# A lookup select in two halves, moved ahead of and between the rotation multiplies

## The chip, the cores and the metric

The kernel runs on the 8 cores of one Trainium2 chip. The metric is the device time of the slowest core in microseconds. Engines are TensorE (PE in the rows, PEld its weight loads), VectorE (DVE), ScalarE (ACT), GpSimd (POOL) and SyncE (SP).

## The reference, cut to what matters

Two layers, each an attention and a feed-forward block, combined as `x + attention * silu(ffn)`. Layer 0 has 16 heads with causal softmax over 512 tokens per batch entry and a mixture of experts. Layer 1 has 16 heads with a rotation of half of the columns of a query, and a feed-forward whose weights are looked up in a table of 16 values:

```python
def _ghost_linear(x, idx, lut):
    w = lut[idx]
    return jnp.einsum('bsh,oh->bso', x, w)
gate = _ghost_linear(x, gate_idx, lut)
up = _ghost_linear(x, up_idx, lut)
h = jax.nn.silu(gate) * up
return _ghost_linear(h, down_idx, lut)
```

The softmax of a head is `softmax(where(causal, q @ k.T * scale, -1e30)) @ v`, and the rotation of a pair of columns is `(even * c - odd * s, odd * c + even * s)`.

## The kernel before

**The lookup.** The kernel makes the looked-up weights itself, ahead of their use in layer 1's feed-forward, in 16 chunks of 288 columns that are strewn over the program: chunk 0 at the start, 1 to 5 in the heads of layer 0, 6 to 8 among the experts, 9 between the layers, 10 to 15 in the heads of layer 1. A chunk has these steps, each on its engine:

- `lut_prepare` (VectorE, lines 273 to 285): copies the indices to bytes and makes a mask from each of their bits.
- `lut_leaves` (GpSimd, L294) and `lut_leaves_scalar` (ScalarE, L303): eight leaves; a leaf takes one of two neighbouring table values by bit 0. In layer 0 and among the experts GpSimd makes all eight; in the heads of layer 1 it makes four and ScalarE the other four. Each leaf raises `leaves_done`.
- `lut_select` (VectorE, L317): three levels of a predicated copy. Level 1 (`FIRST_LEVEL`) takes 4 of 8 leaves by bit 1 in one instruction over 128x1152 elements, the wide level; level 2 is 128x576, level 3 128x288 (`LATER_LEVELS`). It waits for all eight leaves and six steps of preparing (`bits_done`), and each level waits for the one before (`level_done`).
- `lut_high` (ScalarE, L328) rounds the result, `lut_low` (GpSimd, L336) takes the rest.

**The heads.** `heads` handles 8 pairs of heads, h = 2p and 2p + 1, with each engine's program written out by hand; the order on an engine is that of the text, and semaphores tie engines together. At an even head VectorE's part (from L986 on) takes the maxima of all score tiles but the widest (`maxes`, L959), the reciprocal of the sums of the head before (`invert`, L966), then `turns(p + 1)`, then the widest tile's maximum, and then the wide select of chunk `chunk_of[p - 1]`. At an odd head it does the outputs (L980), in layer 0 the low parts of folded weights (L393 to L399), the later selects of that chunk and the preparing of the next one's bits.

`turns` rotates the next pair's queries, in layer 0 its keys as well. For each of them VectorE multiplies TensorE's result by the sines (L944) and by the cosines (L945) and shuffles neighbours (L947). In layer 0 GpSimd then adds the two into the query tiles QE, QO or the key tiles KE, KO (L1038); in layer 1, where only queries turn in the loop, VectorE adds them (L953). TensorE computes queries, values and transposes (L830), and only then the keys, so there is time between the two multiplies of layer 0. ScalarE takes the exponentials (L886), copies transposed probabilities (L895), and in layer 1, right behind the last exponential of an odd head, makes its four leaves. GpSimd in a pair turns (layer 0), subtracts for the outputs (L1042), does `lut_low` and makes its leaves.

**The experts.** In `experts` VectorE does per expert low halves (L1270, L1299), the gated multiply (L1294) and the scaling (L1285), while GpSimd takes low halves of weights (L1140). The wide select of chunks 6 to 8 stands at the end of experts 1, 3 and 5, the later ones an expert later.

## Time and profile before

| what | value |
|---|---|
| median of 3 runs | 426.58 us (424.97 to 426.89) |
| the profiled execution | 426.02 us, span of its slowest core 424.2 us |
| TensorE busy | 350.1 us, 83% |
| VectorE busy | 287.7 us, 68% |
| ScalarE busy | 224.0 us, 53% |
| GpSimd busy | 180.9 us, 43% |
| wide select, 16 times | 30.2 us in all |

All rows below are of that execution's slowest core, and their times run from the start of its span. The heads of layer 0 lie at some 30 to 181 us, the experts to 280, the part between the layers to 317, the heads of layer 1 to 400, and the last feed-forward after that. A row in order of time has the start, the duration, the engine, the line, the operation with its output and inputs, their shapes, and how many instructions are merged in it; in brackets stands how long the engine was idle before it and what ended that.

### The profile page before, as it was taken

The numbers are of one execution on the slowest core, as the hardware profiler recorded it, in microseconds if no ns is written. First come the engines' busy times: TensorE is split into PE (matmuls) and PEld (weight loads), VectorE is DVE, ScalarE is ACT, GpSimd is POOL, SyncE is SP. The second block draws the span as 40 slices with busy tenths as digits, with TensorE's granted clock in tenths as the row PEclk, the third lists the DMA queues.
The fourth block names the chain that finished last, engine by engine and source line by source line (L and its number), as shares of the span: only waits on it lengthen the run. The fifth ranks groups of instructions, "written<-read, shape, count | busy, mean of one in ns | idle before, by whom it ended". The sixth has DMA issues, their size and how long they took to land. (4 is left out here: it accounts for less than half of the span.)

```text
span 424.2 us, 5933 instructions; the slowest of 8 cores (417.2 to 424.2 us)
## 1 busy us (share of the span) xinstructions
PE 350.1 (83%) x1772; PEld 252.9 (60%) x1772; DVE 287.7 (68%) x620; ACT 224.0 (53%) x568; POOL 180.9 (43%) x202
## 2 busy tenths in 40 slices
PE   4754696997978988889999999959776997887695
PEld 3633374655645655468778887746554755554495
DVE  2733886589887796211998988759955788887341
ACT  3351355565574566533827364444462778887530
POOL 1604422456967764340979694140300223444200
PEclk9866977999988888888888888767896999998999
DMA  6331100330342110142373827004400011110000
GB/s 181 97 94 45 44 19 15 74 88 3 100 95 94 40 38 4 39 109 93 127 211 121 201 67 193 1 2 152 158 3 0 8 33 27 29 26 14 13 3 25
DMA packets 17128, 28.48 MB, mean 67 GB/s; under 512 B 3172, under 2 KB 9664, under 8 KB 16968
## 3 DMA queue, kind: packets, MB, share of 16 engines
q1 hardware_dynamic: 15080, 26.04, 21.5%
q10 hardware_dynamic: 2016, 2.07, 1.9%
q8 instruction: 14, 0.23, 0.2%
q14 instruction: 18, 0.15, 0.1%
HBM read 27.78 MB, written 0.32 MB: 66 GB/s over the span
## 5 line engine op out<-in xcount | busy, mean ns | idle before, releaser
L294 POOL TENSOR_SCALAR all_lut_leaf<-all_lut_bit,all_lut_steps,all_lut_table 128x288 f32<-128x288 int32 x104 | 67.5, 663 | 57.7 <-DVE all_lut_bits L285 56.7
L886 ACT ACTIVATE hd_probs<-hd_s_ps,hd_negmax 128x128 f32<-128x128 f32 (+2 forms) x96 | 51.7, 544 | 53.2 <-DVE hd_negmax L959 52.7
L959 DVE TENSOR_REDUCE hd_negmax<-hd_s_ps 128x1 f32<-128x128 f32 (+2 forms) x96 | 45.1, 502 | 17.4 <-PE hd_s_ps L814 14.1
L317 DVE COPY_PREDICATED all_lut_leaf<-all_lut_bits,all_lut_leaf 128x1152 f32<-128x1152 uint8 (+2 forms) x48 | 51.6, 1075 | 6.3 <-POOL all_lut_leaf L294 4.4
L830 PE MATMUL hd_t_ps<-all_identity,hd_probs 128*128 128x128 f32 x256 | 43.4, 297 | 13.4 <-ACT hd_probsT L895 12.7
L830 PEld LDWEIGHTS hd_t_ps<-all_identity,hd_probs 128*128 128x128 f32 x256 | 31.3, 151 | 29.0 <-issue 21.6
L336 POOL TENSOR_TENSOR all_lut_weights_lo<-all_lut_leaf,all_lut_weights_hi 128x288 fp32r<-128x288 f32 x16 | 13.2, 823 | 62.3 <-ACT all_lut_weights_hi L328 62.3
L895 ACT ACTIVATE hd_probsT<-hd_t_ps 128x128 f32<-128x128 f32 (+1 forms) x64 | 26.0, 430 | 24.3 <-PE hd_t_ps L830 24.0
L812 PE MATMUL hd_s_ps<-at0i_KE,hd_QE 128*128 128x128 f32 (+3 forms) x64 | 28.7, 565 | 8.6 <-POOL at0i_KO L1038 5.4
L1038 POOL TENSOR_TENSOR hd_QE<-all_gate,hd_RS 64x512 f32<-64x512 f32 x8 | 10.2, 1276 | 43.2 <-DVE hd_RS L947 42.4
L1042 POOL TENSOR_TENSOR head_outputs<-head_outputs_unsplit,head_outputs 128x512 fp32r<-128x512 f32 (+1 forms) x14 | 15.6, 1117 | 21.3 <-ACT head_outputs L901 21.0
L944 DVE TENSOR_TENSOR hd_RS<-hd_fold_ps,at0i_sin 128x512 f32<-128x512 f32 x16 | 11.0, 687 | 19.6 <-PE hd_fold_ps L79 19.6
L1270 DVE SCALAR_TENSOR_TENSOR moe_UL<-moe_up_ps,moe_b_up,moe_UH 128x512 fp32r<-128x512 f32 x16 | 11.2, 740 | 18.9 <-ACT moe_UH L1222 18.9
L812 PE MATMUL hd_s_ps<-at0i_KO,hd_QO 128*128 128x128 f32 (+3 forms) x64 | 23.5, 477 | 0.0
L812 PE MATMUL hd_s_ps<-at_KO,hd_QO 128*128 128x256 f32 (+1 forms) x32 | 14.4, 534 | 10.0 <-ACT hd_probs L886 10.0
L838 PE MATMUL hd_o_ps<-hd_probsT,at0i_V 128*64 128x512 f32 (+3 forms) x128 | 20.9, 473 | 1.4 <-ACT hd_probsT L895 1.4
L812 PEld LDWEIGHTS hd_s_ps<-at0i_KE,hd_QE 128*128 128x128 f32 x64 | 13.5, 252 | 12.2 <-issue 11.0
L886 ACT ACTIVATION_READ_ACCUMULATOR hd_probs<-hd_s_ps,hd_negmax 128x1 f32 x96 | 19.1, 199 | 0.0
L1140 POOL TENSOR_TENSOR moe_lo_up<-at_moe_raw_up,moe_hi_up 128x512 fp32r<-128x512 f32 x8 | 11.2, 1395 | 16.7 <-ACT moe_hi_up L1216 16.7
L838 PEld LDWEIGHTS hd_o_ps<-hd_probsT,at0i_V 128*64 128x64 f32 x128 | 9.0, 146 | 14.0 <-issue 10.8
L812 PE MATMUL hd_s_ps<-at_KE,hd_QE 128*128 128x256 f32 (+1 forms) x32 | 13.8, 514 | 4.2 <-DVE hd_QO L953 2.3
L328 ACT ACTIVATE all_lut_weights_hi<-all_lut_leaf 128x288 fp32r<-128x288 f32 x16 | 7.1, 441 | 18.9 <-DVE all_lut_leaf L317 18.6
(307 smaller groups left out, 1006.0 us busy)
## 6 DMA issues: line engine op xcount, KB each, us to landing
weights_to_fold<-in_fold SPq DMA_DIRECT2D x8, 640.0 KB, 4.6
at0i_stage_fold<-in_fold SPq DMA_DIRECT2D x8, 448.0 KB, 5.1
at_moe_raw_up<-in_w_up SPq DMA_DIRECT2D x8, 256.0 KB, 4.3
at_moe_raw_gate<-in_w_gate SPq DMA_DIRECT2D x8, 256.0 KB, 4.9
at_moe_raw_down<-in_w_down SPq DMA_DIRECT2D x8, 256.0 KB, 4.5
all_lut_index<-in_index ACTq DMA_DIRECT2D x14, 144.0 KB, 3.6
head_outputs_unsplit<-inv_sums SPq DMA_DIRECT2D x14, 128.0 KB, 3.8
at0i_stage_plain<-in_plain SPq DMA_DIRECT2D x8, 192.0 KB, 5.0
```

Of the source, the lines that this page charges most:

```text
L294: nc.gpsimd.tensor_scalar(g["leaf"][:, i, :], g["bit0"][:], g["steps"][:, i:i + 1], g["table"][:, 2 * i:2 * i + 1], ALU.mult, ALU.add).the ...
L317: nc.vector.copy_predicated(at[:, :, 0, :], mask, at[:, :, gap, :]).then_inc(lut.level_done, 1)
L336: nc.gpsimd.tensor_tensor(g["LL"][:, cols], g["leaf"][:, 0, :], plain(g["LH"][:, cols]), ALU.subtract).then_inc(lut.lo, 1)
L812: nc.tensor.matmul(out, q[:, p % 2, i * P:(i + 1) * P], kk[:, p % st.kbuf, 0:SEES[i] * P], start=True, stop=False)
L830: mm = nc.tensor.transpose(t_ps[i % 2][:, j * P:(j + 1) * P], PR[:, h % BACK, starts[i] + j, :], ident[:])
L838: mm = nc.tensor.matmul(o_ps[e * LAT:(e + 1) * LAT, FIRST[j] * P:NQ], st.V[:, j, :], PT[:, e, j, FIRST[j] * P:NQ], start=j == 0, stop=j == ...
L886: nc.scalar.activation(PR[:, h % BACK, starts[i]:starts[i + 1], :], score(h, i).rearrange("p (j n) -> p j n", j=SEES[i]), ACT.Exp, bias=NM ...
L895: nc.scalar.activation(PT[:, h % 2, 0:SEES[i], i * P:(i + 1) * P], t_ps[i % 2][:, 0:SEES[i] * P].rearrange("p (j n) -> p j n", j=SEES[i]), ...
L959: nc.vector.tensor_reduce(NM[:, h % BACK, i:i + 1], score(h, i), AX.X, ALU.max, negate=True).then_inc(s.max_done, 1)
L1042: nc.gpsimd.tensor_tensor(st.outs.lo[:, p, :], scaled(p), plain(st.outs.hi[:, p, :]), ALU.subtract).then_inc(s.o_lo, 1)
L1140: nc.gpsimd.tensor_tensor(lo[n][:, e % 2], raw[n][:, e % 2], plain(hi[n][:, e % 2]), ALU.subtract).then_inc(w_lo[n], 1)
L1270: ins = V.scalar_tensor_tensor(out=UL[:, e % 2, m, :], in0=ups[e % 2][:, m, :], scalar=b_up[:, e, m:m + 1], in1=plain(UH[:, e % 2, m, :]), ...
```

## The change

`SELECTS` lists four steps where there were three levels: the wide level becomes two instructions over two pairs of leaves each, then come levels 2 and 3. All places that ask for the wide level get both halves, and `level_done` counts to four a chunk. In the heads the halves move. In layer 0 both stand in `turns`, behind the queries' shuffle and ahead of the keys' multiplies. In layer 1 the first half stands at the head of `turns`, ahead of the queries' multiplies, and the second stays behind the widest tile's maximum. The last pair has no turns, so both halves of its chunk stay in the old place.

```diff
-FIRST_LEVEL, LATER_LEVELS = range(1, 2), range(2, LUT_BITS)
+SELECTS = ((1, slice(0, 2)), (1, slice(2, 4)), (2, slice(0, 2)), (3, slice(0, 1)))
+FIRST_HALF, SECOND_HALF, FIRST_LEVEL, LATER_LEVELS, ALL_LEVELS = range(0, 1), range(1, 2), range(0, 2), range(2, 4), range(0, 4)
...
-def lut_select(nc, dve, g, lut, chunk, levels=range(1, LUT_BITS)):
-
-    leaf, bits = g["leaf"], g["bits"]
+def lut_select(nc, dve, g, lut, chunk, steps=ALL_LEVELS):
+
+    leaf, bits, count = g["leaf"], g["bits"], len(SELECTS)
     dve.wait_ge(lut.leaves_done, LUT_HALF * (chunk + 1))
     dve.wait_ge(lut.bits_done, 6 * (chunk + 1))
-    for level in levels:
+    for step in steps:
+        level, part = SELECTS[step]
         pairs, gap = LUT_HALF >> level, 1 << (level - 1)
         at = leaf[:].rearrange("p (n two) c -> p n two c", n=pairs)
-        mask = bits[:, level, :].unsqueeze(1).to_broadcast([P, pairs, LUT_CHUNK])
-        wait(dve, lut.level_done, 3 * chunk + level - 1)
-        nc.vector.copy_predicated(at[:, :, 0, :], mask, at[:, :, gap, :]).then_inc(lut.level_done, 1)
+        mask = bits[:, level, :].unsqueeze(1).to_broadcast([P, part.stop - part.start, LUT_CHUNK])
+        wait(dve, lut.level_done, count * chunk + (step if level > 1 else 0))
+        nc.vector.copy_predicated(at[:, part, 0, :], mask, at[:, part, gap, :]).then_inc(lut.level_done, 1)
...
             def turns(p):
 
+                if layer == 1 and p - 2 in chunk_of:
+                    lut_select(nc, dve, g, lut, chunk_of[p - 2], FIRST_HALF)
                 for i, kind in enumerate(KINDS_ROPED):
+                    if kind == "key" and p - 2 in chunk_of:
+                        lut_select(nc, dve, g, lut, chunk_of[p - 2], FIRST_LEVEL)
                     r = NK * p + i
...
                 if e == 0 and p - 1 in chunk_of:
-                    lut_select(nc, dve, g, lut, chunk_of[p - 1], FIRST_LEVEL)
+                    placed = () if p + 1 == PAIRS else (FIRST_LEVEL if layer == 0 else FIRST_HALF)
+                    if len(placed) < len(FIRST_LEVEL):
+                        lut_select(nc, dve, g, lut, chunk_of[p - 1], FIRST_LEVEL[len(placed):])
```

VectorE at an even head of layer 0, before. The `all_lut_leaf` rows are selects, with 4, 2 or 1 times 288 columns, the `hd_RS` and `all_gate` rows the rotation (queries, then keys), and `hd_negmax` the maxima.

```order
L944 TENSOR_TENSOR hd_RS<-hd_fold_ps,at0i_sin 128x512
L945 TENSOR_TENSOR all_gate<-hd_fold_ps,at0i_cos 128x512
L947 STREAM_SHUFFLE hd_RS<-hd_RS 128x512
L944 TENSOR_TENSOR hd_RS<-hd_fold_ps,at0i_sin 128x512
L945 TENSOR_TENSOR all_gate<-hd_fold_ps,at0i_cos 128x512
L947 STREAM_SHUFFLE hd_RS<-hd_RS 128x512
L959 TENSOR_REDUCE hd_negmax<-hd_s_ps 128x1
L317 COPY_PREDICATED all_lut_leaf<-all_lut_bits,all_lut_leaf 128x4x288
L959 TENSOR_REDUCE hd_negmax<-hd_s_ps 128x1 x3
```

The same place of VectorE's program after the change:

```order
L950 TENSOR_TENSOR hd_RS<-hd_fold_ps,at0i_sin 128x512
L951 TENSOR_TENSOR all_gate<-hd_fold_ps,at0i_cos 128x512
L953 STREAM_SHUFFLE hd_RS<-hd_RS 128x512
L319 COPY_PREDICATED all_lut_leaf<-all_lut_bits,all_lut_leaf 128x2x288 x2
L950 TENSOR_TENSOR hd_RS<-hd_fold_ps,at0i_sin 128x512
L951 TENSOR_TENSOR all_gate<-hd_fold_ps,at0i_cos 128x512
L953 STREAM_SHUFFLE hd_RS<-hd_RS 128x512
L965 TENSOR_REDUCE hd_negmax<-hd_s_ps 128x1 x4
```

Both halves now stand between the two rotations, and the four maxima follow each other. This holds for four pairs.

VectorE at an even head of layer 1, before:

```order
L966 RECIPROCAL hd_inv_sums<-hd_sums 128x2
L944 TENSOR_TENSOR hd_RS<-hd_pj_ps,loaded_ahead 128x256
L945 TENSOR_TENSOR all_gate<-hd_pj_ps,loaded_ahead 128x256
L947 STREAM_SHUFFLE hd_RS<-hd_RS 128x256
L953 TENSOR_TENSOR hd_QE<-all_gate,hd_RS 64x256
L953 TENSOR_TENSOR hd_QO<-all_gate,hd_RS 64x256
L959 TENSOR_REDUCE hd_negmax<-hd_s_ps 128x1
L317 COPY_PREDICATED all_lut_leaf<-all_lut_bits,all_lut_leaf 128x4x288
L959 TENSOR_REDUCE hd_negmax<-hd_s_ps 128x1
```

The same place of VectorE's program after the change:

```order
L972 RECIPROCAL hd_inv_sums<-hd_sums 128x2
L319 COPY_PREDICATED all_lut_leaf<-all_lut_bits,all_lut_leaf 128x2x288
L950 TENSOR_TENSOR hd_RS<-hd_pj_ps,loaded_ahead 128x256
L951 TENSOR_TENSOR all_gate<-hd_pj_ps,loaded_ahead 128x256
L953 STREAM_SHUFFLE hd_RS<-hd_RS 128x256
L959 TENSOR_TENSOR hd_QE<-all_gate,hd_RS 64x256
L959 TENSOR_TENSOR hd_QO<-all_gate,hd_RS 64x256
L965 TENSOR_REDUCE hd_negmax<-hd_s_ps 128x1
L319 COPY_PREDICATED all_lut_leaf<-all_lut_bits,all_lut_leaf 128x2x288
L965 TENSOR_REDUCE hd_negmax<-hd_s_ps 128x1
```

One half moved ahead of the rotation, the other stands where the wide select stood. This holds for five pairs.

## Rows read from the trace of the kernel before

**Rows 1.** Busy us (x instructions) by engine in two stages; then clock, DMA.
```profile
core 2: us, PE busy (x) PEld busy (x) DVE busy (x) ACT busy (x) POOL busy (x), PEclk, DMA share, GB/s
220.00:260.00 40.00, 40.00 (x154) 33.23 (x153) 37.11 (x51) 21.50 (x37) 31.99 (x29) 0.81 0.51 136
340.00:380.00 40.00, 32.37 (x220) 22.27 (x218) 35.05 (x91) 31.69 (x88) 15.38 (x23) 1.00 0.13 31
```
**Rows 2.** VectorE in order of time, two pairs of layer 0.
```profile
111.87 0.69 DVE L944 TENSOR_TENSOR hd_RS<-hd_fold_ps,at0i_sin 128x512 f32<-128x512 f32 x1 [1.80 <-PE hd_fold_ps L79]
...
114.30 2.50 DVE L317 COPY_PREDICATED all_lut_leaf<-all_lut_bits,all_lut_leaf 128x1152 f32<-128x1152 uint8 x1
...
147.54 0.69 DVE L944 TENSOR_TENSOR hd_RS<-hd_fold_ps,at0i_sin 128x512 f32<-128x512 f32 x1 [2.95 <-PE hd_fold_ps L79]
...
149.97 2.17 DVE L317 COPY_PREDICATED all_lut_leaf<-all_lut_bits,all_lut_leaf 128x1152 f32<-128x1152 uint8 x1
```
**Rows 3.** GpSimd in order of time, the same two pairs.
```profile
106.70 4.52 POOL L294 TENSOR_SCALAR all_lut_leaf<-all_lut_bit,all_lut_steps,all_lut_table 128x288 f32<-128x288 int32 x8 [0.20 <-DVE all_lut_bits L285]
111.49 1.27 POOL L1038 TENSOR_TENSOR hd_QE<-all_gate,hd_RS 64x512 f32<-64x512 f32 x1 [0.26 <-POOL all_lut_leaf L294]
...
114.23 1.26 POOL L1038 TENSOR_TENSOR at0i_KE<-all_gate,hd_RS 64x512 f32<-64x512 f32 x1
115.57 2.32 POOL L1038 TENSOR_TENSOR at0i_KO<-all_gate,hd_RS 64x512 f32<-64x512 f32 x1
...
141.08 4.52 POOL L294 TENSOR_SCALAR all_lut_leaf<-all_lut_bit,all_lut_steps,all_lut_table 128x288 f32<-128x288 int32 x8 [0.20 <-DVE all_lut_bits L285]
```
**Rows 4.** ScalarE in order of time: the first exponential behind a wide select.
```profile
117.34 0.37 ACT L886 ACTIVATE hd_probs<-hd_s_ps,hd_negmax 128x128 f32<-128x128 f32 x1 [2.15 <-DVE hd_negmax L959]
...
152.68 0.37 ACT L886 ACTIVATE hd_probs<-hd_s_ps,hd_negmax 128x128 f32<-128x128 f32 x1 [1.81 <-DVE hd_negmax L959]
```
**Rows 5.** TensorE in order of time: the transposes that wait for ScalarE's copies.
```profile
120.08 1.70 PE L830 MATMUL hd_t_ps<-all_identity,hd_probs 128*128 128x128 f32 x7 [2.68 <-ACT hd_probsT L895]
...
154.59 1.12 PE L830 MATMUL hd_t_ps<-all_identity,hd_probs 128*128 128x128 f32 x7 [1.49 <-ACT hd_probsT L895]
```
**Rows 6.** Groups by shape, VectorE, layer 1: count | busy us, mean ns | idle.
```profile
L317 DVE COPY_PREDICATED all_lut_leaf<-all_lut_bits,all_lut_leaf 128x1152 f32<-128x1152 uint8 x5 | 7.2, 1431 | 0.0
L317 DVE COPY_PREDICATED all_lut_leaf<-all_lut_bits,all_lut_leaf 128x576 f32<-128x576 uint8 x5 | 4.0, 798 | 0.0
```
**Rows 7.** Experts, in order of time: VectorE, then GpSimd, then TensorE.
```profile
254.16 3.38 DVE L1294 TENSOR_TENSOR moe_G<-moe_UP,all_gate 128x512 f32<-128x512 f32 x2
...
258.90 2.33 DVE L1299 TENSOR_TENSOR moe_GL<-moe_G,moe_GH 128x512 fp32r<-128x512 f32 x2
...
255.25 1.73 POOL L1140 TENSOR_TENSOR moe_lo_gate<-at_moe_raw_gate,moe_hi_gate 128x512 fp32r<-128x512 f32 x1
...
260.79 0.51 PE L77 MATMUL moe_down_ps<-moe_GH,moe_hi_down 128*128 128x512 f32 x1
```
**Rows 8.** VectorE in order of time, layer 1: one period, and the last select.
```profile
352.55 0.17 DVE L966 RECIPROCAL hd_inv_sums<-hd_sums 128x2 f32<-128x2 f32 x1 [0.44 <-ACT hd_probs L886]
...
357.18 0.17 DVE L966 RECIPROCAL hd_inv_sums<-hd_sums 128x2 f32<-128x2 f32 x1 [0.51 <-ACT hd_probs L886]
357.26 0.42 DVE L944 TENSOR_TENSOR hd_RS<-hd_pj_ps,loaded_ahead 128x256 f32<-128x256 f32 x1
...
359.26 0.68 DVE L959 TENSOR_REDUCE hd_negmax<-hd_s_ps 128x1 f32<-128x512 f32 x1
...
362.23 0.17 DVE L966 RECIPROCAL hd_inv_sums<-hd_sums 128x2 f32<-128x2 f32 x1 [0.44 <-ACT hd_probs L886]
...
388.29 1.46 DVE L317 COPY_PREDICATED all_lut_leaf<-all_lut_bits,all_lut_leaf 128x1152 f32<-128x1152 uint8 x1 [1.30 <-ACT all_lut_leaf L303]
```
**Rows 9.** ScalarE in order of time, the same period of layer 1.
```profile
357.04 2.17 ACT L303 ACTIVATE all_lut_leaf<-all_lut_bit,all_lut_table,all_lut_steps 128x288 f32<-128x288 int32 x4
...
361.41 0.70 ACT L886 ACTIVATE hd_probs<-hd_s_ps,hd_negmax 128x512 f32<-128x512 f32 x1
```
**Rows 10.** GpSimd in order of time, the same period of layer 1.
```profile
360.85 1.00 POOL L1042 TENSOR_TENSOR head_outputs<-head_outputs_unsplit,head_outputs 128x256 fp32r<-128x256 f32 x1 [2.70 <-ACT head_outputs L901]
```

More of the change, by code:

```diff
@@ L304, in lut_leaves_scalar @@
                              scale=g["steps"][:, i:i + 1]).then_inc(lut.leaves_done, 1)
-def lut_select(nc, dve, g, lut, chunk, levels=range(1, LUT_BITS)):
-    leaf, bits = g["leaf"], g["bits"]
+def lut_select(nc, dve, g, lut, chunk, steps=ALL_LEVELS):
+    leaf, bits, count = g["leaf"], g["bits"], len(SELECTS)
     dve.wait_ge(lut.leaves_done, LUT_HALF * (chunk + 1))
     dve.wait_ge(lut.bits_done, 6 * (chunk + 1))
-    for level in levels:
+    for step in steps:
+        level, part = SELECTS[step]
         pairs, gap = LUT_HALF >> level, 1 << (level - 1)
         at = leaf[:].rearrange("p (n two) c -> p n two c", n=pairs)
-        mask = bits[:, level, :].unsqueeze(1).to_broadcast([P, pairs, LUT_CHUNK])
-        wait(dve, lut.level_done, 3 * chunk + level - 1)
-        nc.vector.copy_predicated(at[:, :, 0, :], mask, at[:, :, gap, :]).then_inc(lut.level_done, 1)
-    if chunk == LUT_CHUNKS - 1 and LUT_BITS - 1 in levels:
-        dve.wait_ge(lut.level_done, 3 * LUT_CHUNKS)
+        mask = bits[:, level, :].unsqueeze(1).to_broadcast([P, part.stop - part.start, LUT_CHUNK])
+        wait(dve, lut.level_done, count * chunk + (step if level > 1 else 0))
+        nc.vector.copy_predicated(at[:, part, 0, :], mask, at[:, part, gap, :]).then_inc(lut.level_done, 1)
+    if chunk == LUT_CHUNKS - 1 and count - 1 in steps:
+        dve.wait_ge(lut.level_done, count * LUT_CHUNKS)
         nc.vector.copy_predicated(leaf[:, 0, LUT_CHUNK - D:], bits[:, 0, LUT_CHUNK - D:], g["zero"][:].to_broadcast([P, D])).then_inc(lut.zeroed, 1)
 def lut_high(nc, act, a, g, lut, chunk):
-    act.wait_ge(lut.level_done, 3 * (chunk + 1))
+    act.wait_ge(lut.level_done, len(SELECTS) * (chunk + 1))
     if chunk == LUT_CHUNKS - 1:
```

## The prediction

> **What bounds the kernel now.** I read the busy time by stage first. In the experts' stage TensorE is busy for all of its 40 us, in the heads of layer 1 for 32.4 of 40, while there VectorE is busy for 35.1 [rows 1]. So a few tenths on VectorE among the experts can hide, and in layer 1 they cannot unless a wait covers them. The change touches nothing but VectorE's order, so next I read VectorE in order of time in both head stages, and beside it the engines that it waits for or that wait for it.
>
> In layer 0 a pair of heads goes like this: VectorE turns the queries, stands idle until TensorE has the keys (1.80 us in one pair, 2.95 in another), turns the keys, takes the widest score tile's maximum, and then runs the wide select, 2.50 and 2.17 us [rows 2]. ScalarE waits behind that select for the next head's maximum: 2.15 and 1.81 us idle [rows 4]. TensorE in turn waits for ScalarE's copies, 2.68 and 1.49 us [rows 5]. This happens in four pairs that the change alters (the two others: selects of 2.16 and 2.15 us, idle time of 1.80 on ScalarE in both, stalls of 2.34 and 1.20 on TensorE); in them the select is on the path, and its length too has a cause: with nothing beside it the same select takes 1.43 us, the half as wide one 0.80 [rows 6]. At 114.30 GpSimd's key addition has just begun (114.23, 1.26 us); the select ends at 116.80, which is 1.3 after that addition's end at 115.49; GpSimd's next addition, begun at 115.57, takes 2.32 in place of 1.27 and ends at 117.89, 1.09 after the select [rows 2, 3]. The two engines took turns, an instruction each.
>
> In layer 1 the period of a pair is 9.68 us (reciprocals at 352.55 and 362.23) and has two parts in series. ScalarE: exponentials, four lookup leaves (357.04 to 359.21), copies, two exponentials. VectorE: reciprocal at 362.23, then output, later selects, preparing bits, maxima, and so on to the next period's exponentials [rows 8, 9]. What VectorE does between its reciprocals at 357.18 and 362.23 (rotation, maximum, wide select, maximum) has only the 0.44 idle before the second as cover [rows 8]; and ScalarE takes the maximum that ends at 359.94 only at 361.41, 1.47 later [rows 8, 9].
>
> **Layer 0: both halves into the idle stretch.** They leave the place behind the maximum and go between the rotations, in four pairs. They wait there for GpSimd's eight leaves, which end at 111.22 in the pair of 111.87 (106.70 + 4.52) and at 145.60 in that of 147.54 [rows 3]. GpSimd begins the queries' addition 0.26 after its leaves [rows 3]; VectorE needs one signal only, and I let it come first, 0.03 after them. Queued behind the half on VectorE are the other half, the key multiplies and the maximum, and ScalarE's exponential waits for the maximum. No row shows two selects in sequence with GpSimd waiting, so I bound this. The lower bound is that the halves go straight on, 1.5 us in all (2 x 0.80 less the overlap of starts). The upper is that GpSimd comes between. The nearest row is that of two multiplies among the experts: 3.38 us for two, where a multiply of as many columns takes 0.69 [rows 2], with GpSimd's instruction of 255.25 stretched to 1.73 across them [rows 7]. I take the upper: half to 112.0, addition to 113.1 (the 1.09 of above), half to 113.85. Key multiplies that began at 111.87 begin 2.0 later. In the other pair it is 145.63, 146.4, 147.5, 148.2 against 147.54, so 0.7 later. ScalarE gets the widest tile's maximum that much later, so what it gains is its idle time less the delay: 2.15 - 2.0 = 0.15 and 1.81 - 0.7 = 1.1. The other two pairs, read in the same way, give 0.75 and 0.9. Sum: **2.9 us gained**, where 8.98 us of long selects (2.16, 2.50, 2.15, 2.17) have left the tail. Each gain is below TensorE's stall in its pair [rows 5], so nothing else cuts it. With the lower bound the delays are 0.05, 0.9, 0 and 0, the gains 1.75, 1.25, 1.8 and 1.8, cut by TensorE's stalls of 1.20 and 1.49 in the last two: 5.7 us.
>
> The long selects above show the turns: 2.50 us with an addition just begun, 1.43 without [rows 2, 3, 6]. The Trainium skill has a rule for them that speaks against splitting (SBUF — State Buffer, "Who interferes with whom"): VectorE with two SBUF inputs and a GpSimd instruction that reads SBUF exclude each other for a whole instruction, and whoever issued first has the port. By that rule, and the trace agrees with it so far, each boundary between two halves is a place where a waiting GpSimd instruction goes in, which gives the 2.9; without it the halves run on and give the 5.7.
>
> **Layer 1: the first half ahead of the rotation.** The order moves it in front of the multiplies of the queries in five pairs. A half's wait is not for its own four leaves but for all eight, and the last four are ScalarE's. In the profile they run from 357.04 to 359.21, right behind the exponential that the reciprocal at 357.18 waited for [rows 8, 9]. The old place never waited for them, but for the last pair, which has no rotation: there the select stands 1.30 us until ScalarE's leaf [rows 8]. So VectorE, which went on at 357.26, now stands until 359.24. Behind it are queued the rotation, the two query additions and the maximum. Step by step: half to 360.0; rotation to the maximum's end keeps its length, 357.26 to 359.94, so to 362.6; second half to 363.35; maximum of the next head to 363.7; reciprocal at 363.7 in place of 362.23. ScalarE's exponential goes to 362.7 from 361.41, ends 0.8 later and does not hold the reciprocal longer. The period grows by **1.5 us**; the idle of 1.98 added and 0.05 for splitting are covered by 0.5 of idle and seams. A floor comes from ScalarE's side alone: 1.98 + 0.76 - 1.47 = 1.3. Further, GpSimd's output subtraction starts 1.64 after the leaves' end (360.85 against 359.21) and takes some 0.75, so it meets the first query addition, which now falls at 361.2 and reads two tiles in SBUF [rows 9, 10]. That costs up to 0.4, in the four pairs that have that subtraction; not at all if these two do not exclude each other. I take 0.35. Layer 1: 5 x 1.5 + 4 x 0.35 = **8.9 us lost**; between 6.45 (5 x 1.29) and 10.
>
> **The splits elsewhere.** Among the experts there are three. GpSimd's next subtraction comes between the halves, so the select ends 1.1 later, but then the multiplies of 254.16, which stood behind GpSimd anyway, start almost where they did and end 0.3 later. The first of the two low halves of 258.90, with TensorE using it at 260.79, has hardly any room in the last of the three [rows 7]; the first two chunks have over 1 us. 0.3 us. At the start, between the layers, and in the last pair of each layer the halves follow each other in the old place: 2 x 0.80 - 1.43 = 0.17 each before the overlap, 0.1 after it. Whether these four are on the path I leave open and count them, 0.4.
>
> **Sum.** -2.9 + 8.9 + 0.3 + 0.4 = +6.7 us. Against the profiled execution's own time of 426.02 (span 424.2 and 1.8 around it) that is 432.7; the median of the runs lies 0.56 above that execution, so I say 433.0, half-way.
>
> **Rivals.** (a) *Straight on*: in layer 0 GpSimd does not get between two halves. For it: its instruction is issued 0.24 after the half starts, and no row shows a case with selects. Against: the multiplies of 254.16 [rows 7]. Layer 0 gives 5.7, experts nothing: 426.02 - 5.7 + 8.9 + 0.4 + 0.3 = 429.9. (b) *Nothing back in layer 0*: the keys' delay reaches TensorE (its fold waits for the key multiplies) and eats the 2.9. For it: the pair with a delay of 2.0. Against: the pair with 2.95 idle [rows 2]. 436. (c) *No slower*: (a) together with layer 1 at its floor of 6.45 and no meeting with GpSimd: -5.7 + 6.45 + 0.4 = +1.2, 427.5. (d) *Faster*: the idle stretch before the keys swallows the whole select, and TensorE and ScalarE move up by all of it. Place: the four pairs; price: -8.98. It decides once layer 1's bill is below 6.85, since 2.13 us (0.5%) is about what a measurement of this kernel can tell from no change; at the floor the time is 426.02 - 8.98 + 6.45 + 0.4 = 423.9. Against it: TensorE's stalls in those pairs sum to 7.7, and the leaves' end at 111.22 leaves 0.65 us of 1.80 [rows 2, 3]. (e) That the change doesn't do what it says: the text speaks of one select between the multiplies of layer 0; in the order both halves stand there, and in layer 1 one half stands ahead of them. It is done as costed here.
>
> **Chances.** Forecast 0.62 (its own range 431 to 435.5), (a) 0.18, (b) 0.08, (c) 0.07, (d) 0.05. The range of 429.0 to 436.5 takes in the forecast, (a) and (b) with the bounds of layer 1 and leaves out (c) and (d). Slower by over 0.5% takes the forecast, (b) and nearly all of (a): 0.84; within 0.5%, (c) and the rest of (a): 0.10; faster 0.06.
>
> **What would show it.** In layer 1: an idle stretch of some 2 us on VectorE ahead of the first half, ended by ScalarE's leaves, five times, and a period of 11.2 to 11.6 us in place of 9.68; if the wait is there and the period is the old one, the loop was not what I took it for. In layer 0: ScalarE's waits of 2.15 and 1.81 for the next head's maximum gone or under 0.3; the two halves 2.6 us from the first's start to the second's end, with a GpSimd addition of about 2 us across them; under (a) 1.5 us. Key multiplies later by 0.7 to 2.0. Among the experts TensorE still busy throughout. What makes the prediction wrong is above all layer 1: it carries more than the whole sum.

## The result

The changed kernel takes **431.78 us** (median of 4 runs, 430.19 to 432.18) against 426.02 for the kernel before (4 runs, 424.97 to 426.89): the ratio is 1.0144 with an interval of 1.0109 to 1.0179, so it is slower. A program on all eight cores has a second, slower state in some of its executions, so every median and ratio here and below is of the runs outside it. The profiled execution took 432.0 us with a span of 430.2, 6.0 more than the span of before. The prediction was 433.0 with a range of 429.0 to 436.5.

Reading marks in order of time from both traces gives the budget. Marks are the starts of VectorE's reciprocals and of the first outputs behind a head stage; the last column is what the prediction's working gives for that stretch.

| stretch | before | after | difference | predicted |
|---|---|---|---|---|
| up to the pairs of layer 0 that change | 92.42 | 91.61 | -0.8 | 0.1 |
| four pairs of layer 0 | 65.82 | 63.01 | -2.8 | -2.9 |
| the last pair of layer 0 | 22.27 | 22.85 | +0.6 | 0.1 |
| experts | 97.03 | 98.47 | +1.4 | +0.3 |
| from the experts to layer 1's pairs | 60.33 | 60.22 | -0.1 | 0.1 |
| five pairs of layer 1 | 48.35 | 56.01 | **+7.7** | **+8.9** |
| the rest | 38.0 | 38.0 | 0.0 | 0.1 |
| span | 424.2 | 430.2 | +6.0 | +6.7 |

The first stretch varies by 3 us from profile to profile (90.4 to 93.5 over all runs below), so its -0.8 is not the change's. The busy time of the engines in the changed kernel's page of the profile, as share of the span and with instructions:

```profile
PE 343.3 (80%) x1772; PEld 244.1 (57%) x1772; DVE 294.0 (68%) x636; ACT 223.7 (52%) x568; POOL 177.9 (41%) x202
```

VectorE has 6.3 us more than before (287.7), and TensorE 6.8 less (350.1), with the same work: it ran at a higher granted clock (a mean of 0.908 over the span for 0.862, between its two levels of 2.4 and 1.2 GHz). VectorE's 6.3 is close to the 6.0 us, but it does not lie where the time was lost: 2.7 of it are in the four pairs of layer 0, which became 2.8 shorter, 2.3 among the experts, and only 0.8 in the five pairs of layer 1, which became 7.7 longer (busy 42.19 and 42.97 us there).

**Layer 1.** VectorE in order of time, one period of the changed kernel, which answers to [rows 8]:

```profile
358.40 0.17 DVE L972 RECIPROCAL hd_inv_sums<-hd_sums 128x2 f32<-128x2 f32 x1 [0.51 <-ACT hd_probs L888]
360.47 0.80 DVE L319 COPY_PREDICATED all_lut_leaf<-all_lut_bits,all_lut_leaf 128x576 f32<-128x576 uint8 x1 [1.90 <-ACT all_lut_leaf L304]
361.16 0.41 DVE L950 TENSOR_TENSOR hd_RS<-hd_pj_ps,loaded_ahead 128x256 f32<-128x256 f32 x1
...
362.36 0.72 DVE L959 TENSOR_TENSOR hd_QE<-all_gate,hd_RS 64x256 f32<-64x256 f32 x1
363.11 0.42 DVE L959 TENSOR_TENSOR hd_QO<-all_gate,hd_RS 64x256 f32<-64x256 f32 x1
363.45 0.68 DVE L965 TENSOR_REDUCE hd_negmax<-hd_s_ps 128x1 f32<-128x512 f32 x1
364.05 0.78 DVE L319 COPY_PREDICATED all_lut_leaf<-all_lut_bits,all_lut_leaf 128x576 f32<-128x576 uint8 x1
364.74 0.40 DVE L965 TENSOR_REDUCE hd_negmax<-hd_s_ps 128x1 f32<-128x256 f32 x1
365.06 0.15 DVE L972 RECIPROCAL hd_inv_sums<-hd_sums 128x2 f32<-128x2 f32 x1
...
369.66 0.17 DVE L972 RECIPROCAL hd_inv_sums<-hd_sums 128x2 f32<-128x2 f32 x1 [0.51 <-ACT hd_probs L888]
```

The wait of 1.90 us is where the prediction put it, ended by ScalarE's leaves, and the reciprocal at 365.06 has lost the idle time that it had ahead of it. From the first reciprocal to the second it takes 6.66 us in place of 5.05 (357.18 to 362.23 in [rows 8]), and from there to the next period 4.60 in place of 4.63. So the period is 11.26 in place of 9.68, 1.58 more, and the first one lost 1.34. ScalarE and GpSimd beside it, in order of time, ScalarE first, which answer to [rows 9, 10]:

```profile
358.26 2.17 ACT L304 ACTIVATE all_lut_leaf<-all_lut_bit,all_lut_table,all_lut_steps 128x288 f32<-128x288 int32 x4
...
364.16 0.69 ACT L888 ACTIVATE hd_probs<-hd_s_ps,hd_negmax 128x512 f32<-128x512 f32 x1 [1.42 <-DVE hd_negmax L965]
...
362.06 0.73 POOL L1050 TENSOR_TENSOR head_outputs<-head_outputs_unsplit,head_outputs 128x256 fp32r<-128x256 f32 x1 [2.70 <-ACT head_outputs L903]
```

ScalarE, which took the widest tile's maximum 1.47 us after it was ready, now waits 1.42 for it. GpSimd's subtraction of 362.06 meets the query addition of 362.36, which takes 0.72 where its twin takes 0.42: the collision is there and costs 0.30.

**Layer 0.** VectorE in order of time, one of the four pairs, as in [rows 2]:

```profile
109.71 2.57 DVE L319 COPY_PREDICATED all_lut_leaf<-all_lut_bits,all_lut_leaf 128x576 f32<-128x576 uint8 x2 [1.18 <-POOL all_lut_leaf L295]
112.17 0.68 DVE L950 TENSOR_TENSOR hd_RS<-hd_fold_ps,at0i_sin 128x512 f32<-128x512 f32 x1
...
113.98 1.67 DVE L965 TENSOR_REDUCE hd_negmax<-hd_s_ps 128x1 f32<-128x512 f32 x4
```

GpSimd, ScalarE and TensorE in the same pair, in that order, as in [rows 3 to 5]:

```profile
105.15 4.52 POOL L295 TENSOR_SCALAR all_lut_leaf<-all_lut_bit,all_lut_steps,all_lut_table 128x288 f32<-128x288 int32 x8 [0.20 <-DVE all_lut_bits L286]
109.93 1.68 POOL L1046 TENSOR_TENSOR hd_QE<-all_gate,hd_RS 64x512 f32<-64x512 f32 x1 [0.26 <-POOL all_lut_leaf L295]
111.68 1.68 POOL L1046 TENSOR_TENSOR hd_QO<-all_gate,hd_RS 64x512 f32<-64x512 f32 x1
...
114.69 0.69 ACT L888 ACTIVATE hd_probs<-hd_s_ps,hd_negmax 128x512 f32<-128x512 f32 x1 [2.35 <-DVE hd_negmax L965]
...
118.10 1.58 PE L832 MATMUL hd_t_ps<-all_identity,hd_probs 128*128 128x128 f32 x7 [1.39 <-ACT hd_probsT L897]
```

The halves begin 0.04 after the leaves, GpSimd's addition begins 0.22 after the first half and is stretched from 1.27 to 1.68 us, and the two halves need 2.57 in all. So GpSimd does get between them. The four maxima behind the keys now stand in one row with nothing between them, so ScalarE's wait for the next head's maximum is gone. Its wait has moved to the widest tile's maximum (2.35), and TensorE's stall is 1.39 where a row of before had 2.68.

**Experts.** Busy time by engine in the two stages of [rows 1], then the granted clock:

```profile
220.00:260.00 40.00, 35.85 (x144) 28.38 (x143) 37.16 (x51) 21.30 (x37) 30.97 (x29) 0.93 0.47 132
340.00:380.00 40.00, 28.88 (x194) 19.84 (x194) 31.98 (x87) 26.29 (x72) 12.71 (x20) 1.00 0.11 27
```

TensorE is no longer busy throughout: 35.85 us of 40, at a granted clock of 0.93, where before it was 40.00 at 0.81. VectorE is busy as much as before (37.16 and 37.11). In order of time VectorE's rows of one expert in the kernel before (which stand beside those of [rows 7] and are not among them) are these:

```profile
230.23 2.56 DVE L317 COPY_PREDICATED all_lut_leaf<-all_lut_bits,all_lut_leaf 128x1152 f32<-128x1152 uint8 x1 [0.97 <-POOL all_lut_leaf L294]
233.98 3.41 DVE L1294 TENSOR_TENSOR moe_G<-moe_UP,all_gate 128x512 f32<-128x512 f32 x2
238.74 2.34 DVE L1299 TENSOR_TENSOR moe_GL<-moe_G,moe_GH 128x512 fp32r<-128x512 f32 x2
...
250.39 2.56 DVE L317 COPY_PREDICATED all_lut_leaf<-all_lut_bits,all_lut_leaf 128x1152 f32<-128x1152 uint8 x1 [0.97 <-POOL all_lut_leaf L294]
```

and in the changed kernel:

```profile
228.28 3.69 DVE L319 COPY_PREDICATED all_lut_leaf<-all_lut_bits,all_lut_leaf 128x576 f32<-128x576 uint8 x2 [0.97 <-POOL all_lut_leaf L295]
233.18 3.41 DVE L1302 TENSOR_TENSOR moe_G<-moe_UP,all_gate 128x512 f32<-128x512 f32 x2
237.95 2.31 DVE L1307 TENSOR_TENSOR moe_GL<-moe_G,moe_GH 128x512 fp32r<-128x512 f32 x2
...
249.57 3.71 DVE L319 COPY_PREDICATED all_lut_leaf<-all_lut_bits,all_lut_leaf 128x576 f32<-128x576 uint8 x2 [0.97 <-POOL all_lut_leaf L295]
254.48 2.31 DVE L1302 TENSOR_TENSOR moe_G<-moe_UP,all_gate 128x512 f32<-128x512 f32 x2
258.16 2.32 DVE L1307 TENSOR_TENSOR moe_GL<-moe_G,moe_GH 128x512 fp32r<-128x512 f32 x2
```

The halves take 3.7 us in place of 2.56. In the second chunk of the stage the multiplies begin 4.90 after the select in place of 3.75, last as long as before, and the low halves come 9.67 after it in place of 8.51: nothing is absorbed. In the third the multiplies begin 4.91 after it in place of 3.77 but take 2.31 in place of 3.38, since only one GpSimd instruction (254.36) falls into them where before it was two (254.02 and 255.25), and the low halves come 8.59 after the select in place of 8.51: all but 0.1 is absorbed. The first goes like the second (9.58 in place of 8.47).

### The profile page after: what moved, and what is told of

It is laid out like the page before. It is cut to its first block and busy times, and to the rows that moved or that the text cites. A ratio compares the mean times of both kernels' runs of the same rounds, so it can differ in the third digit from the quotient of the medians.

```text
span 430.2 us, 5954 instructions; the slowest of 8 cores (426.7 to 430.2 us)
## 1 busy us (share of the span) xinstructions
PE 343.3 (80%) x1772; PEld 244.1 (57%) x1772; DVE 294.0 (68%) x636; ACT 223.7 (52%) x568; POOL 177.9 (41%) x202
## 5 line engine op out<-in xcount | busy, mean ns | idle before, releaser
L319 DVE COPY_PREDICATED all_lut_leaf<-all_lut_bits,all_lut_leaf 128x576 f32<-128x576 uint8 x64 | 58.1, 926 | 20.0 <-ACT all_lut_leaf L304 10.8
L832 PE MATMUL hd_t_ps<-all_identity,hd_probs 128*128 128x128 f32 x256 | 41.9, 289 | 12.0 <-ACT hd_probsT L897 11.6
L832 PEld LDWEIGHTS hd_t_ps<-all_identity,hd_probs 128*128 128x128 f32 x256 | 30.1, 147 | 27.1 <-issue 21.1
L814 PE MATMUL hd_s_ps<-at0i_KE,hd_QE 128*128 128x128 f32 (+3 forms) x64 | 27.1, 538 | 8.1 <-POOL at0i_KO L1046 4.8
L1046 POOL TENSOR_TENSOR hd_QE<-all_gate,hd_RS 64x512 f32<-64x512 f32 x8 | 11.9, 1486 | 41.9 <-DVE hd_RS L953 41.1
L1050 POOL TENSOR_TENSOR head_outputs<-head_outputs_unsplit,head_outputs 128x512 fp32r<-128x512 f32 (+1 forms) x14 | 15.0, 1071 | 22.9 <-ACT head_outputs L903 22.6
L814 PE MATMUL hd_s_ps<-at0i_KO,hd_QO 128*128 128x128 f32 (+3 forms) x64 | 22.0, 453 | 2.2 <-ACT hd_probs L888 2.2
L1243 ACT ACTIVATE moe_GH<-moe_G 128x512 fp32r<-128x512 f32 x16 | 9.6, 632 | 19.3 <-DVE moe_G L1302 19.3
L78 PE MATMUL moe_down_ps<-moe_GH,moe_hi_down 128*128 128x512 f32 x32 | 14.2, 443 | 4.2 <-DVE moe_GL L1307 4.2
```

The lines of the kernel that those rows point to most:

```text
L78: nc.tensor.matmul(out, w_hi, x_hi, start=first, stop=False)
L319: nc.vector.copy_predicated(at[:, part, 0, :], mask, at[:, part, gap, :]).then_inc(lut.level_done, 1)
L814: nc.tensor.matmul(out, q[:, p % 2, i * P:(i + 1) * P], kk[:, p % st.kbuf, 0:SEES[i] * P], start=True, stop=False)
L832: mm = nc.tensor.transpose(t_ps[i % 2][:, j * P:(j + 1) * P], PR[:, h % BACK, starts[i] + j, :], ident[:])
L1046: nc.gpsimd.tensor_tensor(dst, RM[rows, r % 2, 0:cols], RS[rows, r % 2, 0:cols], ALU.add).then_inc(s.rp_done, 1)
L1050: nc.gpsimd.tensor_tensor(st.outs.lo[:, p, :], scaled(p), plain(st.outs.hi[:, p, :]), ALU.subtract).then_inc(s.o_lo, 1)
```

## The experiments

**The theory** was that of the prediction, with the budget's sizes: layer 1's wait for ScalarE's leaves carries the loss (7.7 us); in layer 0 the placement gains and the boundary between the halves gives part of it back; a split costs wherever GpSimd has an instruction waiting. **The rival** was that the splits carry most of the loss, since they touch all 16 chunks, and that the wait in layer 1 is hidden. e1 to e4 ran on one chip, e5 to e8 on a second, e9 to e12 on a third, each group with its own runs of the kernel before. That kernel's median was 424.93, 430.09 and 430.19 us, so kernels of different groups are compared by their ratios. A ratio is not quite the quotient of the two medians; they differ by 0.7% in e2 and by about 0.2% at most in the others.

| | kernel | median us | ratio to before (95%) | 4 pairs, layer 0 | experts | 5 pairs, layer 1 |
|---|---|---|---|---|---|---|
| e1 | halves placed in layer 0 only | 427.24 | 1.0043 (1.0018 to 1.0069) | 62.9 | 98.1 | 48.0 |
| e2 | half placed in layer 1 only | 443.94 | 1.0381 (1.0321 to 1.0441) | 75.1 | 98.7 | 56.0 |
| e3 | split, nothing placed | 434.74 | 1.0213 (1.0173 to 1.0254) | 74.5 | 98.4 | 49.6 |
| e4 | no split, select placed in layer 0 | 420.21 | 0.9868 (0.9834 to 0.9902) | 61.0 | 95.7 | 48.3 |
| e5 | after, half behind the additions | 428.69 | 0.9974 (0.9937 to 1.001) | 63.0 | 99.8 | 48.2 |
| e6 | after, half waits for GpSimd only | 428.62 | 0.9967 (0.9939 to 0.9995) | 63.0 | 98.4 | 49.0 |
| e7 | before, split in the experts only | 433.21 | 1.0078 (1.0038 to 1.0118) | 67.3 | 99.8 | 48.4 |
| e8 | before, layer 1's wait only | 438.52 | 1.0211 (1.0164 to 1.0258) | 67.3 | 97.4 | 56.8 |
| e9 | the changed kernel again | 435.02 | 1.0094 (1.0071 to 1.0118) | 63.0 | 99.8 | 56.0 |
| e10 | e1 again | 427.88 | 0.9946 (0.9918 to 0.9974) | 63.0 | 99.8 | 48.8 |
| e11 | e4 again | 421.81 | 0.9800 (0.9739 to 0.986) | 60.9 | 96.3 | 49.8 |
| e12 | e5 again | 427.85 | 0.9966 (0.9926 to 1.0006) | 63.1 | 98.5 | 48.1 |

The three columns at the right are stretches of each profiled execution in us, between the marks of the budget above; before has 65.8, 97.0 and 48.4 there.

### The change in parts

e1 is the changed kernel without the half ahead of layer 1's rotation:

```diff
-                if layer == 1 and p - 2 in chunk_of:
-                    lut_select(nc, dve, g, lut, chunk_of[p - 2], FIRST_HALF)
...
-                    placed = () if p + 1 == PAIRS else (FIRST_LEVEL if layer == 0 else FIRST_HALF)
+                    placed = FIRST_LEVEL if layer == 0 and p + 1 < PAIRS else ()
```

> The changed kernel with its layer 0 part alone: both halves between the rotations in layer 0, both halves in the old place in layer 1. My theory (layer 1's wait for ScalarE's leaves carries the loss): the time is below before by what layer 0 gives back less the splits, 424 to 425 us. Rival (the loss comes from the splits or from layer 0): 427 or more.

e2 is the other part alone (the first cut), and e3 has the split with every half in the old place (the second):

```diff
-                    if kind == "key" and p - 2 in chunk_of:
-                        lut_select(nc, dve, g, lut, chunk_of[p - 2], FIRST_LEVEL)
...
-                    placed = () if p + 1 == PAIRS else (FIRST_LEVEL if layer == 0 else FIRST_HALF)
+                    placed = FIRST_HALF if layer == 1 and p + 1 < PAIRS else ()
```

```diff
-                if layer == 1 and p - 2 in chunk_of:
-                    lut_select(nc, dve, g, lut, chunk_of[p - 2], FIRST_HALF)
...
-                    if kind == "key" and p - 2 in chunk_of:
-                        lut_select(nc, dve, g, lut, chunk_of[p - 2], FIRST_LEVEL)
...
-                    placed = () if p + 1 == PAIRS else (FIRST_LEVEL if layer == 0 else FIRST_HALF)
+                    placed = ()
```

> The changed kernel with its layer 1 part alone: one half ahead of the rotation in layer 1, both halves in the old place in layer 0. My theory: before plus 7.7 us (five periods, longer by 1.34 and four times 1.58) and up to 1.5 for splits, so 434 to 435.5 us. Rival (layer 1's part matters little): 428 or less.

> Only the split, every half in the old place. If GpSimd takes its turn between two halves, layer 0 loses up to 1.1 us in each of its five pairs and the experts their 0.3 to 1.4: 428 to 432 us. Rival (halves run on, the split is free): 426.0 to 426.5.

The period in layer 1 behaves as the theory says: 56.0 us for five pairs where the half stands ahead of the rotation, 48 to 50 where it does not. But the two kernels with the halves in layer 0's old place are slower than expected by 8 and by 3 us, and the table says where: the four pairs there take 75, not 66. VectorE's two halves behind the widest tile's maximum, in order of time in e3, and GpSimd beside them:

```profile
115.60 0.67 DVE L961 TENSOR_REDUCE hd_negmax<-hd_s_ps 128x1 f32<-128x512 f32 x1
116.19 3.28 DVE L319 COPY_PREDICATED all_lut_leaf<-all_lut_bits,all_lut_leaf 128x576 f32<-128x576 uint8 x2
119.37 1.07 DVE L961 TENSOR_REDUCE hd_negmax<-hd_s_ps 128x1 f32<-128x128 f32 x3
...
117.12 1.68 POOL L1042 TENSOR_TENSOR at0i_KO<-all_gate,hd_RS 64x512 f32<-64x512 f32 x1
```

The halves need 3.28 us where the undivided select of [rows 2] needed 2.17 or 2.50, since GpSimd's key addition goes in between. The next head's maxima stand behind them, so the delay is on the path. Over the four pairs the halves take 4.1 us more than the undivided selects did, which is under half of the 8.7 by which the stretch grew. VectorE also waits for TensorE ahead of the queries' multiplies in three pairs (1.12, 1.43 and 0.80 us), in the kernel before in one (0.81); what makes TensorE late there was not looked for. Without the placement in layer 0 the split alone costs 2.1%, so the placement repairs a loss that the split would make there. e1 missed its 424 to 425 us too and lies where the rival had it, at 427 or more; its stretches (62.9 and 48.0 us) are those of the theory, and e10 below takes the total up.

e4 leaves the split out and puts the undivided select where the change puts the halves:

```diff
                 for i, kind in enumerate(KINDS_ROPED):
+                    if kind == "key" and p - 2 in chunk_of:
+                        lut_select(nc, dve, g, lut, chunk_of[p - 2], FIRST_LEVEL)
...
-                if e == 0 and p - 1 in chunk_of:
+                if e == 0 and p - 1 in chunk_of and (layer == 1 or p + 1 == PAIRS):
```

> The kernel before with one edit: in layer 0 the wide select, in one instruction, between the rotations; all else as before. If turns between halves cost what I priced (1.1 us a pair), the key multiplies are late by 0 to 0.9 us and layer 0 gives 5.7: 420 to 421 us. Rival (the split doesn't matter there): 2.8 to 3 given, 423.

It is as expected, and faster than both kernels. VectorE, then GpSimd, in order of time in e4:

```profile
108.77 1.46 DVE L317 COPY_PREDICATED all_lut_leaf<-all_lut_bits,all_lut_leaf 128x1152 f32<-128x1152 uint8 x1 [1.20 <-POOL all_lut_leaf L294]
110.11 0.67 DVE L946 TENSOR_TENSOR hd_RS<-hd_fold_ps,at0i_sin 128x512 f32<-128x512 f32 x1
...
108.99 2.33 POOL L1040 TENSOR_TENSOR hd_QE<-all_gate,hd_RS 64x512 f32<-64x512 f32 x1 [0.26 <-POOL all_lut_leaf L294]
```

Here GpSimd waits instead: its addition takes 2.33 us, and the select takes 1.46, the length that it has with nothing beside it [rows 6]. The key multiplies begin 1.34 after the select's start, with the halves 2.46. Over four pairs this is 61.0 us against 63.0: of the 4.8 us that the placement is worth in this profiled execution, the boundary between the halves gives back 2.0.

### Layer 1's wait by itself

e5 moves the first half from the head of `turns` to its end, behind the two query additions:

```diff
-                if layer == 1 and p - 2 in chunk_of:
-                    lut_select(nc, dve, g, lut, chunk_of[p - 2], FIRST_HALF)
                 for i, kind in enumerate(KINDS_ROPED):
...
+                if layer == 1 and p - 2 in chunk_of:
+                    lut_select(nc, dve, g, lut, chunk_of[p - 2], FIRST_HALF)
```

> The changed kernel, but in layer 1 the first half stands behind the two query additions in place of ahead of the rotation; the same instructions. There ScalarE's leaves are all but done (359.21 against 359.26 in the trace of before). My theory (the wait is what costs, not the move): the period falls back to 9.6 to 9.8 us from 11.26, and the time is 7 to 8 us below that of the changed kernel, some 424 us. Rival (the half ahead of the maximum costs because the maximum comes later): period 10.4 or more, 428 us.

e6 keeps the place and lets the half wait for GpSimd's four leaves only, which are those that it reads:

```diff
-                             scale=g["steps"][:, i:i + 1]).then_inc(lut.leaves_done, 1)
+                             scale=g["steps"][:, i:i + 1]).then_inc(lut.leaves_act, 1)
...
-    dve.wait_ge(lut.leaves_done, LUT_HALF * (chunk + 1))
+    shared = max(chunk + 1 - LUT_HEADS1.start, 0)
+    dve.wait_ge(lut.leaves_done, LUT_HALF * (chunk + 1) - 4 * shared)
+    if shared and steps != FIRST_HALF:
+        dve.wait_ge(lut.leaves_act, 4 * shared)
```

> The changed kernel, but the first half in layer 1 waits for GpSimd's four leaves alone (a signal of its own for ScalarE's), the only ones that it reads. They end 1.06 us earlier than ScalarE's in the trace of before (358.15 against 359.21). My theory: VectorE's idle time ahead of the half falls from 1.9 to 0.85 us, and the period from 11.26 to 10.1 to 10.3, the time by 5 us, to 426 or 427. Rival (it is no matter of how long the wait is): period 11 or more.

e8 is the kernel before with the wait alone, and no instruction moved or split:

```diff
+                if layer == 1 and p - 2 in chunk_of:
+                    dve.wait_ge(lut.leaves_done, LUT_HALF * (chunk_of[p - 2] + 1))
                 for i, kind in enumerate(KINDS_ROPED):
```

> The kernel before with one wait added and no instruction moved or split: in layer 1 VectorE waits for all eight leaves ahead of the rotation, where the first half of the changed kernel does. My theory (the wait is the cost): period 11.1 to 11.3 us in place of 9.68, the time 7 to 8 us above before, 433. Rival (wait and moved half share the cost): period 10.5 or less, 430 or less.

VectorE in order of time, one period of e5:

```profile
354.38 0.17 DVE L972 RECIPROCAL hd_inv_sums<-hd_sums 128x2 f32<-128x2 f32 x1 [0.44 <-ACT hd_probs L888]
...
361.10 0.79 DVE L319 COPY_PREDICATED all_lut_leaf<-all_lut_bits,all_lut_leaf 128x576 f32<-128x576 uint8 x1
...
364.07 0.17 DVE L972 RECIPROCAL hd_inv_sums<-hd_sums 128x2 f32<-128x2 f32 x1 [0.44 <-ACT hd_probs L888]
```

the half in e6:

```profile
358.74 0.81 DVE L322 COPY_PREDICATED all_lut_leaf<-all_lut_bits,all_lut_leaf 128x576 f32<-128x576 uint8 x1 [0.84 <-POOL all_lut_leaf L295]
```

and e8:

```profile
361.99 0.17 DVE L968 RECIPROCAL hd_inv_sums<-hd_sums 128x2 f32<-128x2 f32 x1 [0.52 <-ACT hd_probs L886]
364.06 0.43 DVE L946 TENSOR_TENSOR hd_RS<-hd_pj_ps,loaded_ahead 128x256 f32<-128x256 f32 x1 [1.90 <-ACT all_lut_leaf L303]
...
365.73 0.95 DVE L955 TENSOR_TENSOR hd_QO<-all_gate,hd_RS 64x256 f32<-64x256 f32 x1
```

A wait of 1.90 gives a period of 11.26 (11.46 in e8), one of 0.84 gives 9.91, none gives 9.69; before had 9.68. So the wait makes the loss, and the split has no part in it: e8 splits nothing and its five pairs grow by 8.4 us (56.8 against 48.4). e8's period is longer than the changed kernel's because the later query addition is the one that meets GpSimd's subtraction, and it takes 0.95 in place of 0.42. e8's total was expected 7 to 8 us above before and is 8.4 above it.

e6 also shows that half the wait costs much less than half: 0.84 us of idle time make the period 0.23 longer, where 10.1 to 10.3 was expected. The rows give two reasons. The cover is the same for a short wait as for a long one: of the idle time ahead of the second reciprocal (0.44) and of the seam between the wide select and the maximum behind it, some 0.65 us are used up in both kernels, an estimate from their rows. And the meeting with GpSimd falls away, since its subtraction comes behind the start of the second addition and neither addition is stretched, VectorE first:

```profile
360.63 0.42 DVE L962 TENSOR_TENSOR hd_QE<-all_gate,hd_RS 64x256 f32<-64x256 f32 x1
361.09 0.42 DVE L962 TENSOR_TENSOR hd_QO<-all_gate,hd_RS 64x256 f32<-64x256 f32 x1
...
361.41 0.73 POOL L1053 TENSOR_TENSOR head_outputs<-head_outputs_unsplit,head_outputs 128x256 fp32r<-128x256 f32 x1 [2.70 <-ACT head_outputs L906]
```

By ratio both e5 and e6 are 1.7 to 1.8% below the changed kernel, some 7.5 us. In microseconds both missed what was expected (424, and 426 to 427): they ran on a chip where the kernel before is 4 us slower than in the result. e9 and e12 below put this to the test on one chip.

### The split among the experts

e7 is the kernel before with the halves in chunks 6 to 8 only. The cut shows the edit of `lut_select` against the changed kernel; the calls in `turns` are gone as in e3:

```diff
+    whole = chunk not in LUT_EXPERTS
+    for step in steps:
+        if whole and step == 1:
+            continue
+        level, part = SELECTS[step]
+        part, inc = (slice(0, 4), 2) if whole and step == 0 else (part, 1)
```

> The kernel before with the split in place among the experts alone (three chunks). The trace of the changed kernel shows two halves of 3.7 us with GpSimd between them, and a period of two experts of 21.3 us in place of 20.2: so 1.1 to 3 us above before, 427 to 428. Rival, my prediction's step (hidden behind TensorE): 426.3 or less.

The interval of the ratio lies above 1: 0.78%, or 3.3 us, for three splits, a little over the 1.1 to 3 that were expected. In the stage column the kernels fall into two groups that don't overlap: 95.7 to 97.4 us in the four with undivided selects there (before, e4, e8, e11), 98.1 to 99.8 in the ten with halves. The means are 96.6 and 99.0, so 2.4 us. The rows above say the same: 1.11, 1.16 and 0.08 us more from select to low halves, 2.35 together. In the pair of profiles of the result 0.8 of it is hidden by another difference: from the last low halves to the end of the stage it is 5.43 us in the kernel before and 4.60 in the changed one. The split has no part in that, since e4 and e8, undivided there, take 4.58 and 4.60.

Whether TensorE could hide the halves is settled by the distances from one chunk's wide select to the next one's, which were read at different granted clocks:

| kernel | experts' chunks | granted clock | TensorE busy, of the two distances | distances, us |
|---|---|---|---|---|
| before | undivided | 0.81 | 40.28 of 40.28 | 20.12, 20.16 |
| e4 | undivided | 0.96 | 37.13 of 40.33 | 20.16, 20.17 |
| e3 | halves | 0.81 | 41.72 of 42.53 | 21.23, 21.30 |
| e9 | halves | 0.84 | 42.52 of 42.52 | 21.23, 21.29 |
| after | halves | 0.88 | 40.00 of 42.53 | 21.24, 21.29 |

A TensorE with a higher clock and idle time leaves the distances as they are, and the halves add 1.1 us at every clock, also in e9, where TensorE is busy for all of the two distances. So TensorE did not set the pace there, even where it was busy for all of the stretch.

### The main kernels once more on one chip

> The changed kernel once more, now on one chip with the next three, since before's own median differed by 5 us between the two chips used so far. Theory: ratio to before 1.014 again (1.011 to 1.018); its period of a pair in layer 1 is 11.2 to 11.3 us, and it is slower than the variant with the half behind the query additions by 5 x 1.5 = 7.5 us (1.7%). Rival (the difference between e5 and the changed kernel was in part one of chips): the two differ by under 1%.

> e1 once more: the splits and the placement in layer 0, nothing moved in layer 1. Stage budget of e1: -2.9 in four pairs, +0.6 in the last pair, +1.4 among the experts, +0.4 in layer 1, so -0.5 us or a ratio of 0.999; e1 measured 1.0043, e5 and e6, which differ from it in layer 1 alone, 0.997. If that 0.7% is one of chips, this and the variant behind the additions agree within 0.3% here. If it is of the kernel, this one is slower by 0.7%, and then the half behind the query additions is worth something in layer 1.

> e5 once more: the changed kernel with layer 1's first half behind the two query additions. Expected ratio 0.997 (0.994 to 1.001), within 0.3% of e10 and 1.7% below the changed kernel. Rival: the same as the changed kernel within 1%, if most of the loss were the splits.

> e4 once more: before with the undivided wide select between the rotations of layer 0. Expected ratio 0.987 (0.984 to 0.990), fastest of the four, by 1.0 to 1.3% against the layer 0 part with halves: 1.9 us in the four pairs, 0.6 in the last pair, 1.4 to 2.4 among the experts.

The changed kernel is slower than before again, by 0.94%. That is less than the first 1.44%, and just below the ratio that was expected. It is 7.2 us above e12 on the same chip (435.02 and 427.85, 1.7%), as expected, and its five pairs of layer 1 take 7.9 us more. The medians of e10 and e12 agree (427.88 and 427.85; their ratios are 0.2% apart), so the placement of layer 1's half behind the additions neither gains nor costs. e1's ratio of 1.0043 against e10's 0.9946 is therefore not the kernel's: its own medians on the two chips are 0.64 us apart, while the median of before differs by 5.3. What the kernel as a whole gains or loses against before therefore hangs on the chip. e11 is the fastest again at 421.81, 2.0% below before, a little more than was expected, but from three runs only (419.57 to 424.26). It is 3.0% below the changed kernel.

What makes before's time differ from chip to chip is shown in part. In the old order the four pairs of layer 0 took 65.8 us in before's profile and 67.3 in both e7 and e8. With the placed halves they took 62.9 to 63.1 in all seven profiles, and those are of at least three chips. The old order depends on TensorE there: VectorE idled 1.80 us ahead of the keys at 111.87, where the granted clock of that core was 0.95 from 92 to 125 us, and 2.95 at 147.54, where it was 0.83 from 125 to 158 [rows 2]. In e8's profiled core, at a mean of 0.81 in both stretches, three of the four pairs idled 2.95 to 2.97 us. The first of them, from VectorE's rows in order of time:

```profile
114.01 0.69 DVE L946 TENSOR_TENSOR hd_RS<-hd_fold_ps,at0i_sin 128x512 f32<-128x512 f32 x1 [2.95 <-PE hd_fold_ps L79]
```

With the selects in the idle stretch VectorE sets the pace, and e9's profiled core kept 62.95 us at a granted clock of 0.81. So the gain of the placement is 2.8 us where the old order had two fast pairs, and 4.3 where it had none. This accounts for 1.5 of the 4 to 5 us by which before was slower on the two later chips; the rest was not looked for.

## Why the prediction held, point by point

**Direction, size and cause of the whole.** Slower, by 5.8 us where +6.7 was summed; the cause named as the heaviest, layer 1's wait, carries more than the whole difference, as e5, e8 and e12 show. Rival (e) is out by the rows: the change does as the order said.

**Layer 1, predicted 8.9, measured 7.7.** The mechanism was right in each link: the wait (1.90 of a forecast 1.98), the rotation and the maximum queued behind it, the 0.44 of cover used up, the meeting with GpSimd (0.30 for 0.35). What was too large is the pair's price, 1.58 for 1.85. Each half moves what follows by 0.69 and not by 0.76 or 0.75 (360.47 to 361.16, 364.05 to 364.74); together they are 0.13 of the 0.27. The meeting gives 0.05, and the rest is in seams of a few hundredths each. The floor in the working is off by a slip: 1.98 + 0.76 - 1.47 is 1.27 and not 1.29 a pair, so 6.35 and not 6.45; nothing hangs on it.

**Layer 0, predicted 2.9, measured 2.8.** The choice between the bounds was right: 2.57 us for two halves with an addition stretched across them (1.68 where I had said about 2), so rival (a) is out. e4 shows what its 5.7 would have been: 4.8, with the select undivided. Rival (d) needed 8.98, and even the undivided select gave no more than that 4.8. Rival (b) is out too: the delay of the keys did not reach TensorE's end of the pair, whose stall fell from 2.68 to 1.39. That the sum came out within 0.1 us is in part luck. From reciprocal to reciprocal the four pairs gained 0.7, 0.4, 1.1 and 0.5 us where the working has 0.75, 0.15, 0.9 and 1.1, so the last is off by 0.6 and the others make up for it. And against a kernel before whose TensorE ran at 0.81 there, as in e7 and e8, the same placement is worth 4.3. Rival (d)'s condition leaves out the 0.4 that its own sum counts: layer 1's bill would have had to be below 6.45 and not 6.85.

**The experts, predicted 0.3, measured 1.4 here and 2.4 over all profiles.** This step failed. I read that the multiplies of 254.16 "stood behind GpSimd anyway" and said of the first two chunks that they have over 1 us of room. The runs show the opposite pairing: only in the third chunk, whose rows I had read, does a shorter pair of multiplies take up the delay; in the first two the multiplies keep their length and everything behind them moves by 1.1. And the room itself was read from a TensorE that was busy for all of 40 us, as if it set the pace. It did not: in the table above the distances between the selects are 20.1 to 20.2 us undivided and 21.2 to 21.3 with halves, whatever the clock and however busy TensorE. In the changed kernel's profile TensorE even idles, for 2.53 us in one place, until VectorE's low halves come:

```profile
239.80 0.48 PE L78 MATMUL moe_down_ps<-moe_GH,moe_hi_down 128*128 128x512 f32 x1 [2.53 <-DVE moe_GL L1307]
```

"TensorE still busy throughout", which was to confirm the step, did not hold in this profile, by this row and by the busy time above; in e9 it held over the two distances of the table, and the halves cost the same, so it was no sign of anything. The failure is of the size of the error in layer 1 and of the other sign. That the sum came out close is therefore luck: by stages the two misses are +1.1 and -1.2.

**The splits elsewhere, predicted 0.4.** Not resolved. The last pair of layer 0 came out +0.6 here, but over all profiles it takes 20.0 to 22.9 us with and without halves, so one difference says nothing.

By these sizes layer 1's step is a loss of 1.3 to 1.8% (e9 against e12 by ratios and by medians, e5 and e6 against the result). The placement in layer 0 without any split is a gain of 1.3 to 2.0% (e4, e11), and with the splits everywhere it is between a gain of 0.5% and a loss of 0.4% (e10, e1): they take most of it back.
